# An embedding-interaction tower: half-height left products, a batched first tile and a paired first order

## What was changed

The pair (0, 2) of layer 0, formed before as 117 rows by 1024 columns, becomes LEFT: 32 rows by two shifts, with the two banks on the two halves of the partitions (128 rows by 512 columns), and its two matmuls take 64 rows each, on rows 0 to 63 and 64 to 127. The copies of x are chosen anew (seven spare rows are added to three of them, and two LEFT tiles are loaded beside the five copies). Tile 0 is gathered, transposed, staged, written and loaded in three batches of fields (16, 16 and 7); x of its half 1 goes into room of t and s. Layer 0 has an accumulator for each half. Tile 0 runs in the paired order (both halves of layer 1 behind each other, then layer 0 of tile 1), and x of half 1 of tile 1 is loaded into the room of t and s behind it. In tile 0 and half 0 of tile 1 the hidden rows are written from ScalarE's queue. The transposes of tile 2 stand behind the first step of layer 1 of tile 1.

```
-SHIFT_BASE_STEP = [(9, 1), (24, 1), (18, 2), (24, 3), (4, 3)]
+SHIFT_BASE_STEP = [(0, 1), (3, 1), (6, 1), (0, 0), (17, 0)]
...
+LEFT_SHIFTS = (18, 19)
+LEFT_ROWS = 32
+HALF = P // NBANK
...
+BATCHES = ((0, 2), (2, 4), (4, 5))
...
-UNITS0 = [[(0, 2)], [(0, 3), (1, 3), (2, 3)], [(0, 4), (1, 4), (2, 4)]]
+UNITS0 = [[LEFT], [(0, 3), (1, 3), (2, 3)], [(0, 4), (1, 4), (2, 4)]]
...
+        left_tiles = sb("left_tiles", [P, 2, BANK])
...
+        spare_head, spare_right = t_tiles[:, 1], s_tiles[:, SPARE_RIGHT]
...
-        ps_0 = ps("ps_0", [P, COLS])
+        ps_0 = [ps(f"ps_0{h}", [P, COLS]) for h in range(HALVES)]
...
+            def load_paired_x(i):
+
+                sp.wait_ge(units_formed, before(i, L0_PAIRED).units)
+                sp.wait_ge(x_written, (i + 1) * (16 * X_WRITES))
...
-            write_x(0)
-            load_x(0, 0)
-            load_s(0, 0)
-            load_x(0, 1, C0.units)
...
+            write_first_x(0)
+            load_first_x(0, 0)
+            load_first_x(0, 1)
+            write_first_x(1)
+            load_first_x(1, 0)
+            write_first_x(2)
+            load_first_x(2, 0)
+            load_first_x(1, 1)
+            load_first_x(2, 1)
+            load_s(0, 0, S_BEGIN, None)
...
+            def left_part(acc, slot, first):
+                weights = w0_sb[:, PLAIN0.index(LEFT), :]
+                for q in range(NBANK):
+                    rows = slice(q * HALF, (q + 1) * HALF)
+                    mm = nc.tensor.matmul(acc[:, q * BANK:(q + 1) * BANK], weights[rows], unit_ring[rows, slot, 0, :],
+                                          start=first, stop=False)
+                mm.then_inc(plains_used, 1)
...
+            for i in range(PAIRED):
+                layer0_odd(i)
+                layer1_even(i)
+                layer1_odd(i, L1_PAIRED, hook=lambda: next_x(i + 1, (i + 1) % EMBS, gathers(i + 1)))
+                layer0_even(i, L0_PAIRED)
...
+            def form_left(slot, lefts):
+                nc.vector.tensor_tensor(unit_ring[:, slot, 0, :], lefts[:, 0, :], lefts[:, 1, :],
+                                        ALU.mult).then_inc(units_formed, 1)
```

More of the change, by code:

```diff
@@ L52 @@
 P0 = GROUPS * F
-SHIFT_BASE_STEP = [(9, 1), (24, 1), (18, 2), (24, 3), (4, 3)]
+SHIFT_BASE_STEP = [(0, 1), (3, 1), (6, 1), (0, 0), (17, 0)]
 NX = len(SHIFT_BASE_STEP)
-X_ORDER = (0, 2, 1, 3, 4)
-XROWS = max(b + s * (GROUPS - 1) for b, s in SHIFT_BASE_STEP) + F
+X_ORDER = (3, 0, 1, 2, 4)
+LEFT = (NX, NX)
+LEFT_SHIFTS = (18, 19)
+LEFT_ROWS = 32
+HALF = P // NBANK
+assert LEFT_ROWS * len(LEFT_SHIFTS) == HALF
+SPARE = F - LEFT_ROWS
+SPARE_FROM = {0: LEFT_ROWS, 3: (LEFT_ROWS + LEFT_SHIFTS[0]) % F, 4: (LEFT_ROWS + LEFT_SHIFTS[1]) % F}
+SPARE_PAIRS = ((0, 3), (0, 4))
+ROWS0 = P0 + SPARE
+SPARE_RIGHT, SPARE_LEFT = 4, 3
+LANDED = {j: 16 * (1 + (j in SPARE_FROM)) for j in range(NX)}
+LEFT_LANDED = 16 * 2 * NBANK
+XROWS = max([b + s * (GROUPS - 1) + F for b, s in SHIFT_BASE_STEP] + [LEFT_ROWS + s for s in LEFT_SHIFTS]
+            + [f + SPARE for f in SPARE_FROM.values()])
 XD = F * D
@@ L64, with batch_of, runs_by_batch, count_runs @@
 X_WRITES = 3
+BATCHES = ((0, 2), (2, 4), (4, 5))
+PER_PIECE = P // D
+BATCH_FIELDS = [(lo * PER_PIECE, min(hi * PER_PIECE, F)) for lo, hi in BATCHES]
+FIRST_WRITES = [1 + (lo < AGAIN) for lo, _ in BATCHES]
+def batch_of(row):
+    return next(n for n, (lo, hi) in enumerate(BATCH_FIELDS) if lo <= row % F < hi)
+def runs_by_batch(needed):
+    latest = [max(batch_of(row) for row in rows) for rows in needed]
+    runs = [[] for _ in BATCHES]
+    begin = 0
+    for r in range(1, len(latest) + 1):
+        if r == len(latest) or latest[r] != latest[begin]:
+            runs[latest[begin]].append((begin, r))
+            begin = r
+    return runs
+X_RUNS = [runs_by_batch([[r + base + step * g for g in range(GROUPS)] for r in range(F)])
+          for base, step in SHIFT_BASE_STEP]
+SPARE_RUNS = {j: runs_by_batch([[f + r] for r in range(SPARE)]) for j, f in SPARE_FROM.items()}
+LEFT_RUNS = [runs_by_batch([[r + shift for shift in shifts] for r in range(LEFT_ROWS)])
+             for shifts in ((0,), LEFT_SHIFTS)]
+def count_runs(runs):
+    return sum(len(run) for run in runs)
+FIRST_LANDED = [16 * (count_runs(X_RUNS[j]) + (count_runs(SPARE_RUNS[j]) if j in SPARE_FROM else 0))
+                for j in range(NX)]
+FIRST_LEFT_LANDED = 16 * NBANK * sum(count_runs(runs) for runs in LEFT_RUNS)
 RY, RX, UY, VX = 4, 5, 16, 8
-UNITS0 = [[(0, 2)], [(0, 3), (1, 3), (2, 3)], [(0, 4), (1, 4), (2, 4)]]
+UNITS0 = [[LEFT], [(0, 3), (1, 3), (2, 3)], [(0, 4), (1, 4), (2, 4)]]
 UNITS1 = [[(0, j), (1, j), (2, j)] for j in range(RY)] + [[(3, j), (4, j)] for j in range(RY)]
@@ L151 @@
 PER_TILE = plus(C0, C0, C1, C1)
+L1_PAIRED = plus(C0, C0, C1)
+L0_PAIRED = plus(C0, C0, C1, C1)
+PAIRED = 1
 assert PER_TILE.units % NUNIT == 0 and C0.splits == 0 and C1.splits == len(SPLIT_AT)
@@ L255, in interaction_kernel @@
         gathered = [sem(f"gathered{n}") for n in range(EMBS)]
+        first_gathered = [sem(f"first_gathered{n}") for n in range(len(BATCHES))]
+        first_transposed = sem("first_transposed")
+        first_staged = sem("first_staged")
+        first_written = [sem(f"first_written{n}") for n in range(len(BATCHES))]
+        first_x = [[sem(f"first_x{h}_{j}") for j in range(NX)] for h in range(HALVES)]
+        first_left = [sem(f"first_left{h}") for h in range(HALVES)]
         gather_begun = sem("gather_begun")
@@ L328, in _, with write_first_x, to, load_first_x @@
                 sp.dma_start(dst[:], src).then_inc(consts_in, 16)
-            sp.wait_ge(feat_zeroed, 1)
+            sp.wait_ge(feat_zeroed, 3)
             sp.dma_start(feat_b[0:D, :], dense_t).then_inc(dense_in, 16)
+            def write_first_x(n):
+                lo, hi = BATCHES[n]
+                lines = LAST_PIECE if hi == PIECES else P
+                def to(line, count):
+                    return x_dram[0, line:line + (count - 1) * P + lines].rearrange("(t p) b -> p t b", p=lines)
+                if n < len(BATCHES) - 1:
+                    sp.wait_ge(first_staged, n + 1)
+                else:
+                    sp.wait_ge(x_staged, 1)
+                sp.dma_start(to(lo * P, hi - lo), x_stage[0:lines, lo:hi, :]).then_inc(first_written[n], 16)
+                if lo < AGAIN:
+                    upto = min(hi, AGAIN)
+                    sp.dma_start(to(XD + lo * P, upto - lo), x_stage[:, lo:upto, :]).then_inc(first_written[n], 16)
+            def load_first_x(n, h):
+                head, right, lefts = (x_tiles, x_tiles[:, NX - 1, :], left_tiles) if h == 0 else \
+                    (spare_head, spare_right, spare_lefts)
+                sp.wait_ge(first_written[n], 16 * FIRST_WRITES[n])
+                for side in range(2):
+                    for q in range(NBANK):
+                        for run in LEFT_RUNS[side][n]:
+                            at = q * HALF + run[0] * len(LEFT_SHIFTS)
+                            to = q * HALF + run[1] * len(LEFT_SHIFTS)
+                            sp.dma_start(lefts[at:to, side, :], first_left_view(h, side, q, run))\
+                                .then_inc(first_left[h], 16)
+                for j in X_ORDER:
+                    tile = right if j == NX - 1 else head[:, j, :]
+                    for run in X_RUNS[j][n]:
+                        sp.dma_start(tile[run[0] * GROUPS:run[1] * GROUPS, :], first_x_view(h, j, run))\
+                            .then_inc(first_x[h][j], 16)
+                    if j in SPARE_FROM:
+                        whole = head_tiles[:, j, :] if h == 0 else tile
+                        for run in SPARE_RUNS[j][n]:
+                            sp.dma_start(whole[P0 + run[0]:P0 + run[1], :], first_spare_view(h, j, run))\
+                                .then_inc(first_x[h][j], 16)
             def write_x(i):
@@ L342, in write_x, with load_x @@
                 sp.dma_start(again, x_stage[:, 0:AGAIN, :]).then_inc(x_written, 16)
-            def load_x(i, h, last_use=None):
-                written = i * (16 * X_WRITES) + 16 * X_WRITES
+            def load_x(i, h, last_use):
+                written = (i - 1) * (16 * X_WRITES) + 16 * X_WRITES
                 views = [x_view(i, h, j) for j in range(NX)]
-                if last_use is not None:
-                    sp.wait_ge(units_formed, last_use)
+                spares = {j: spare_view(i, h, j) for j in SPARE_FROM}
+                lefts = [(side, q, left_view(i, h, side, q)) for q in reversed(range(NBANK)) for side in range(2)]
+                sp.wait_ge(units_formed, last_use)
@@ new lines, in load_paired_x @@
+            def load_paired_x(i):
+                sp.wait_ge(units_formed, before(i, L0_PAIRED).units)
+                sp.wait_ge(x_written, (i + 1) * (16 * X_WRITES))
+                for q in range(NBANK):
+                    for side in range(2):
+                        sp.dma_start(spare_lefts[q * HALF:(q + 1) * HALF, side, :], left_view(i + 1, 1, side, q))\
```

(189 more changed lines are left out.)

104 lines of the change are left out of this document (83 added, 21 removed).

## The program it belongs to

```
e = stack([tbl_f[ids[:, f]] for f in range(39)], axis=1)          # (2048, 39, 16)

def cin_layer(h, h0, W, b):
    z = einsum('bhd,bmd->bhmd', h, h0).reshape(B, -1, 16)         # all pairs of rows
    return relu(einsum('oc,bcd->bod', W, z) + b[None, :, None])

y0 = cin_layer(e, e, W0, b0)                                      # 39 * 39 pairs -> 128
next_hidden, direct0 = y0[:, :64], y0[:, 64:]
direct1 = cin_layer(next_hidden, e, W1, b1)                       # 64 * 39 pairs -> 128
z = concat([direct0, direct1], axis=1).sum(-1)                    # (2048, 192)
h = relu(concat([z, dense_ctx], axis=1) @ W_top1 + b_top1)
h = relu(h @ W_top2 + b_top2)
out = h @ W_top3
```

## Baseline

| | |
|---|---|
| median of 3 runs | 1536.02 us (1535.42 to 1537.06) |
| profiled execution | 1536.87 us, span 1534.9 us, granted TensorE clock 0.997 |
| TensorE matmul busy | 1445.9 us, 94% |
| VectorE busy | 1409.7 us, 92% |
| ScalarE busy | 546.1 us, 36% |
| GpSimd busy | 1035.8 us, 67% |
| DMA | 254.53 MB, mean 166 GB/s |

### Profiler output for the unedited kernel

The page is one execution under the profiler, slowest core; times in us unless marked ns, Lnnn a source line. Parts: engine busy times, 40 slices in busy tenths (PEclk is TensorE's granted clock), DMA queues, the critical chain, the costliest instruction groups (busy, mean ns, idle before and its releaser), DMA issues.

```text
span 1534.9 us, 14836 instructions
## 1 busy us (share of the span) xinstructions
PE 1445.9 (94%) x4384; PEld 818.7 (53%) x4384; DVE 1409.7 (92%) x1006; ACT 546.1 (36%) x452; POOL 1035.8 (67%) x643
## 2 busy tenths in 40 slices
PE   0189999999999999999999999999999999999999
PEld 0035555555555555555555555555555555555557
DVE  1068999999999999999999999999999999999972
ACT  0022434334333343334233343333233333343346
POOL 7788888888888886798888888885988860000000
PEclk9989999999999999999999999999999999999999
DMA  2478877777777877667768877676667776564500
GB/s 68 107 182 208 196 184 183 184 176 181 184 169 185 195 184 180 176 172 178 183 171 193 191 185 185 157 185 189 173 171 197 183 182 187 161 178 117 151 0 1
DMA packets 105999, 254.53 MB, mean 166 GB/s; under 512 B 19169, under 2 KB 47697, under 8 KB 105962
## 3 DMA queue, kind: packets, MB, share of 16 engines
q1 hardware_dynamic: 85530, 248.83, 62.6%
q0 software_dynamic: 20448, 5.45, 4.5%
HBM read 236.50 MB, written 17.70 MB: 166 GB/s over the span
## 4 chain that ended last, share of the span: by engine, by line
DVE 44%; PE 26%; issue 20%; DMA 5%; POOL 2%; DVEq 1%; SPq 1%; ACT 0%; POOLq 0%; ACTq 0%
DVE unit_ring L778 31%; PE ps L449 16%; DVE low_ring L817 11%; PE ps L459 7%; DMA s_tiles<-x_rows 3%; POOL emb L418 2%; DVE feat_a L862 2%; DMA x_tiles<-x_rows 2%; DVE direct_sums L855 1%; DMA y_rows<-hidden 1%; PE ps L557 0%; PE ps L559 0%; PE ps L558 0%; DVEq L796 0%; PE ps_x L559 0%
## 5 line engine op out<-in xcount | busy, mean ns | idle before, releaser
L418 POOL DMA_INDIRECT emb<-in_tbl,ids_ring x624 | 1026.6, 1645 | 190.1 <-issue 190.1
L449 PE MATMUL ps<-unit_ring,w_sb 128*128 128x512 f32 (+1 forms) x2176 | 986.4, 597 | 27.4 <-DVE unit_ring L778 25.2
L778 DVE TENSOR_TENSOR unit_ring<-s_tiles,t_tiles 128x1024 f32<-128x1024 f32 (+1 forms) x512 | 740.2, 1489 | 0.9 <-DMA s_tiles<-x_rows 0.2
L449 PEld LDWEIGHTS ps<-unit_ring,w_sb 128*128 128x128 f32 (+1 forms) x2176 | 411.7, 191 | 457.6 <-issue 413.2
L637 ACT ACTIVATE high_ring<-unit_ring 128x1536 fp32r<-128x1536 f32 (+1 forms) x256 | 323.8, 1271 | 554.0 <-DVE unit_ring L778 549.3
L817 DVE TENSOR_TENSOR low_ring<-unit_ring,high_ring 128x1536 fp32r<-128x1536 f32 (+1 forms) x256 | 381.4, 1490 | 6.3 <-ACT high_ring L637 6.3
L459 PE MATMUL ps<-high_ring,w_high 128*128 128x512 f32 x640 | 353.7, 553 | 3.6 <-DVE low_ring L817 3.6
L778 DVE TENSOR_TENSOR unit_ring<-x_tiles 117x1536 f32<-117x1536 f32 (+1 forms) x160 | 253.0, 1650 | 70.3 <-DMA x_tiles<-x_rows 70.3
L459 PE MATMUL ps<-low_ring,w_high 128*128 128x512 f32 x640 | 251.9, 394 | 0.0
L459 PE MATMUL ps<-high_ring,w_low 128*128 128x512 f32 x640 | 249.2, 389 | 0.0
L459 PEld LDWEIGHTS ps<-high_ring,w_high 128*128 128x128 f32 x640 | 120.6, 188 | 82.1 <-issue 57.2
(11 more groups left out here) (39 smaller groups left out, 196.8 us busy)
## 6 DMA issues: line engine op xcount, KB each, us to landing
s_tiles<-x_rows SPq DMA_DIRECT2D x160, 512.0 KB, 9.8
x_tiles<-x_rows SPq DMA_DIRECT2D x160, 468.0 KB
t_tiles<-y_rows SPq DMA_DIRECT2D x128, 512.0 KB, 8.1
emb<-in_tbl,ids_ring POOLq DMA_INDIRECT x624
x_rows<-x_stage SPq DMA_DIRECT2D x32, 256.0 KB, 2.4
y_rows<-hidden SPq DMA_DIRECT2D x32, 256.0 KB, 6.7
x_tiles<-in_wt SPq DMA_DIRECT2D x2, 512.0 KB, 7.5
x_rows<-x_stage SPq DMA_DIRECT2D x16, 56.0 KB, 2.0
```

The costliest lines, as they stand in the source:

```text
L418: nc.gpsimd.indirect_dma_start(out=emb[i % EMBS][:, f * D:(f + 1) * D], out_offset=None, in_=tables[f], in_offset=bass.IndirectOffsetOnAxi ...
L449: mm = nc.tensor.matmul(acc[:, q * BANK:(q + 1) * BANK], weights[:, order.index(pair), :], unit_ring[0:rows, slot, n * len(banks) + at, :] ...
L778: nc.vector.tensor_tensor(out[:, 0:len(unit) * len(banks), :], operand(left, [a for a, _ in unit]), operand(right, [b for _, b in unit]), ...
```

## Expected

Past the start TensorE was taken to bound the kernel, VectorE close behind. From 1536 us, 13 came off for the start (16 gained, 3 given back) and 14 for the saved passes: 1509 us, range 1498 to 1523.

## Measured

The edit cost 0.6% of the run time.

The changed kernel took 1546.63 us (median of 9, 1540.98 to 1550.62) against 1537.06 us for the kernel before (median of 9): ratio 1.006, 95% interval 1.0044 to 1.0076. It is slower by about 0.6%. The profiled execution after took 1543.51 us, with a span of 1541.7 us and a granted TensorE clock of 0.990; before it was 1536.87, 1534.9 and 0.997.

A forecast was written before the change was run, and what follows sets the result against it.

The forecast's parts named there:

- The half-height product: Layer 0, pair (0, 2): matmuls on separate row halves save one pass, 0.43 us, times 32 halves: 14 us gained.
- The batched start: Start, tile 0: with most fields loaded ahead, TensorE reaches layer 1 near 94 us instead of 110.49, about 16 us earlier.
- the 66 assumed: Start, tile 0: the last batch of x should be in by about 66 us.
- The paired order: Tiles 0 and 1: s has one room and x of half 1 of tile 1 waits for t and s; 3 us lost.
- way to no gain: Row halves run one after the other; refills of s and x cost a whole x load each, 15 us: 1538 us.

The follow-up runs named there:

- the kernel in the usual order: Changed kernel without the paired order, the late transposes of tile 2 and the refill into the room of t and s; 1522.63 us, ratio 0.9912 to before.

## Review

### Why the prediction was wrong

The forecast was 1509 us, faster by 27; measured was 1546.63, slower by 9.6. The main cause is what the paired order of tile 0 brings with it, which the forecast put at 3 us: with that order taken out, and with it the late transposes and the refill that it needs, the kernel took 1522.63 us, 24.0 less. Three terms stood in the sum.

1. **The half-height product (forecast 14 us gained): the size came true, the mechanism did not.** A tile takes 85.67 us instead of 86.68, in every kernel that has the new product 85.6 to 85.7, and from the sum of tile 1 to that of tile 14 this gave 13.1 to 13.8 us. The forecast took TensorE as the bound, with VectorE just behind, and priced one saved pass of 0.43 us per half, halfway between no overlap and full overlap. TensorE saved more: the four passes of the old pair took 4 * 0.43 = 1.72 us, the four on separate row halves 1.06 (175.24 to 176.30 in TensorE's timeline), so they overlap in part. That is 0.66 us per half, 21 us over 32 halves, and it did not all arrive. VectorE had no wait from 310 to 1400 us in either kernel, so a tile takes as long as VectorE's work in it, and that fell by 0.54 us per half, from 7.81 to 7.27 us for layer 0: 1.07 per tile, which the tile's 1.01 to 1.06 follow. So 14 is near the mark by luck: an overlap taken too small, and a limit on VectorE that the forecast had ruled out. No run changed the product for one engine alone; the limit is read from the traces. The Trainium skill, page "TensorE: Matmul & The Clock Gate", Part 3, "The mechanism", says that tiles on different row groups overlap; the trace agrees, though four passes took 1.06 us and not the 0.86 of two.

2. **The batched start (forecast TensorE in layer 1 at 94 us, 16 gained): mis-sized.** TensorE reached layer 1 at 105.09 us, against 110.49 before. The load time had been read from the kernel before, whose five loads per half became twelve: with the new product on the old start, the first large product came at 80.48 us instead of 75.00 and tile 1 was summed 10.6 us later. The batches bring that point to 71.97 us, but not to the 66 assumed, since the one issuing queue was busy with loads of the second batch until 61.0 us, when it could write the last batch, staged at about 56.2 us. And layer 1 needs a trip of the hidden rows through DRAM: ready at 87.5 us, formed with at 99.85, 12 us later, while TensorE ran out of layer 0 and stood idle for 6 us. Without the paired order, all of the start together is level with before: tile 1 is summed at 298.97 us against 299.91. So batches and spare room, with the two accumulators, pay back what the extra loads cost, and no more: 16 us short of this term.

3. **The paired order (forecast 3 us lost): the step that failed, and the main cause.** With the paired order and what comes with it taken out, the kernel took 24.0 us less than with it and 13.9 less than before, so this term was 21 us too small. Its price is in what follows it. x of half 1 of tile 1 goes into the room of t and s, so its loads were issued at 171.1 us, when the last products of layer 1 of tile 0 had been formed, and VectorE could form its large products at 191.8. Behind it, the transposes of tile 2 were late, and the single issuing queue, which waited for them, held back the x loads, the hidden rows, t and s of half 1 of tile 1: the hidden rows, ready at 207.2 us, were written at 229.9, and VectorE waited another 10.3 us. TensorE idled for 21.7 us from 110 to 300 us, against 3.2 before, and with the longer gaps its granted clock was lower (0.83 in 180 to 200 us, 0.78 in 260 to 280), so that after the second one it came back at half speed. The forecast put the waits for s and for x at 3 us in all without a sum for it, though it named a refill of a whole x load each time, 15 us, as its way to no gain. The work that stands between, layer 0 of half 0 of tile 1, is 7.4 us on VectorE and 11.6 us on TensorE; the refill took 20.7 us from the first issue to the first large product.

Two runs part the price. With the transposes of tile 2 in front of tile 1, the kernel took 1534.87 us, 11.8 less; with the hidden rows written from another queue and t ahead of x as well, 1531.00. So some 16 of the 24 us go with the late transposes and with what stands behind what on one queue, and could be had back inside the paired order. The 8.4 left stand beside an 8.5 us wait for the room of x, which neither run touched; no run gave that x a room of its own, so this part is not tested. The medians carry this split better than the single traces: executions of the changed kernel spread over 10 us, and its profiled one was among the shorter.

Sum, in medians: the new product gains about 14 us, the start around it comes out level, what the paired order brings costs 24; that is +10, as measured. Against the forecast, the start is 16 us off and the order 21, which make up 37 of the 37.6 us between 1509 and 1546.63.

### What to carry to other kernels

Before pricing a saving, ask of each engine how often it waits in the steady part: the one that never waits sets what arrives, and here it was not the one in the forecast. Price a new order by the buffer that it leaves without a spare: take the time at which the room falls free, add the whole load, and compare it with the work that stands in between. Take load times after counting the loads of the new kernel, not of the old: here twelve loads took 9.55 us to issue and five took 4.95, which lengthened the start though the steady part hid it. And when a step is moved back, look at what stands behind its wait on the same queue; one late write held the hidden rows, t and s, which did not need it.

### What the runs showed of the hardware

- Two f32 matmuls of 64 rows, on partitions 0 to 63 and 64 to 127 and into different banks, took 1.06 us for their four passes, against 1.72 us for four passes of 117 rows.
- After an idle gap of 8.1 us TensorE began at half clock: six passes in 5.46 us, then 2.73 us for the next six of the same form; the granted clock was 0.78 over 260 to 280 us and 1.00 over 280 to 300. The two speeds are TensorE's levels of 1.2 and 2.4 GHz.
- Twelve loads of x (28 to 468 KB) took SyncE's queue 9.55 us to issue, from 60.42 to 69.97 us, and five of the larger kind 4.95 us.
- Nine executions of the changed kernel spread from 1540.98 to 1550.62 us, four of the kernel in the usual order from 1522.32 to 1523.49; four are too few to say that the waits are the reason.
